# Query products ahead of the scores in two steps of a head group

### What does this kernel compute?

```python
q_hk = (hidden_q @ Wq.T).reshape(b, s, H, K)
q_big = jnp.einsum('bshk,hkq->bshq', q_hk, w_kc_q)
q_r = jnp.einsum('bshq,hqr->bhsr', q_big, W_qr)
k_r = jnp.einsum('bld,hdr->bhlr', kv_rope, W_kr)
scores = jnp.einsum('bhsr,bhlr->bhsl', q_r, k_r)
attn = jax.nn.softmax(scores, axis=-1)
ctx_c = jnp.einsum('bhsl,bld->bhsd', attn, kv_rope)
ctx_lat = jnp.einsum('bhsd,hkd->bshk', ctx_c, w_kc_kv)
out = ctx_lat.reshape(b, s, H * K) @ Wo.T
```

### What was edited?

In a step that has `qp` tiles (steps 5 and 6 of groups 0, 1 and 2), these come first on TensorE and ScalarE and in the order of the banks. On VectorE their low parts, which stood behind the low part of `ptr`, come right behind the maximum of the step's scores. The low parts of the previous step's `wo2`, which stood between the maximum and the reciprocal, come behind the low part of `ptr` in these steps; elsewhere they stay. The name `into` is the list of the step's `qp` tiles.

```diff
@@ attention_step
-    return order
+    return sorted(order, key=lambda x: x[0] != "qp")
@@ VectorE's loop
+            def values_low(n):
+                for y in attention_step(n):
+                    if y[0] == "wo2":
+                        fold_low1(y)
+
             for n in range(STEPS):
                 u = 16 * (n % 4)
                 for x in attention_step(n):
...
-                        if n > 0:
-                            for y in attention_step(n - 1):
-                                if y[0] == "wo2":
-                                    fold_low1(y)
+                        into = [y for y in attention_step(n) if y[0] == "qp"]
+                        for y in into:
+                            fold_low1(y)
+                        if n > 0 and not into:
+                            values_low(n - 1)
                             step_lags(n - 1)
...
+                        if into and n < NB * G1:
+                            values_low(n - 1)
+                            step_lags(n - 1)
...
-                    elif x[0] != "wo2":
+                    elif x[0] not in ("wo2", "qp"):
                         fold_low1(x)
```

### What did one profiled run look like?

One profiled execution on the slowest core, in us unless ns is written; L12 is line 12 of the kernel. 1 busy time (PEld: TensorE's weight loads), 2 busy tenths in 40 slices (PEclk: granted clock), 3 DMA queues, 4 the chain that ended last, 5 costly groups with the idle time before them and its releaser, 6 DMA issues.

```text
span 565.9 us, 7788 instructions
## 1 busy us (share of the span) xinstructions
PE 538.2 (95%) x2922; PEld 431.8 (76%) x2922; DVE 360.6 (64%) x732; ACT 272.8 (48%) x507; POOL 153.5 (27%) x178
## 2 busy tenths in 40 slices
PE   5999999999899999999999989989999999999997
PEld 2665766867688877799789778779987877777775
DVE  4588479968879995665475478778756343454400
ACT  5875303268857245564464363544245544663200
POOL 6240200310837023221021136200022423595000
PEclk9999999999999999999999999999999999999999
DMA  8430233070070120501320020301005341210001
GB/s 350 196 149 1 93 131 147 28 272 1 0 283 7 51 109 16 235 1 20 139 94 1 1 93 1 142 1 52 1 1 196 125 159 51 63 41 1 2 37 38
DMA packets 7381, 47.09 MB, mean 83 GB/s; under 512 B 816, under 2 KB 1072, under 8 KB 4272
## 3 DMA queue, kind: packets, MB, share of 16 engines
q1 hardware_dynamic: 7344, 46.59, 21.6%
HBM read 45.54 MB, written 1.05 MB: 82 GB/s over the span
## 4 chain that ended last, share of the span: by engine, by line
PE 60%; DVE 26%; ACT 7%; issue 4%; DMA 1%; SPq 0%; POOL 0%; DVEq 0%; ACTq 0%
PE bank L470 12%; PE bank L472 11%; PE bank L471 10%; PE bank L559 3%; PE bank L684 2%; DVE STG L1900 2%; PE bank L809 2%; PE bank L1021 2%; PE bank L1022 2%; PE bank L1020 2%; PE bank L772 2%; PE bank L733 2%; DVE CONST L1583 2%; PE bank L481 1%; DMA STG<-in_wq 1%
## 5 line engine op out<-in xcount | busy, mean ns | idle before, releaser
L2023 POOL TENSOR_SCALAR PW<-PW,CONST 128x256 f32<-128x256 f32 x64 | 29.8, 479 | 117.3 <-DVE CONST L1801 108.3
L1962 POOL TENSOR_TENSOR RING<-STG,RING 128x512 fp32r<-128x512 f32 (+1 forms) x27 | 31.6, 1199 | 79.4 <-DVE NX L1477 40.9
L1900 DVE TENSOR_TENSOR STG<-STG,bank 128x512 f32<-128x512 f32 x33 | 22.5, 682 | 33.1 <-ACT STG L1387 33.0
L470 PE MATMUL bank<-XT,RING 128*128 128x512 f32 (+1 forms) x104 | 38.3, 368 | 2.3 <-DVE STG L1900 1.4
L1991 POOL TENSOR_SCALAR STG<-STG,CONST 128x512 f32<-128x512 f32 x24 | 19.5, 833 | 73.5 <-DVE CONST L1591 73.5
L1319 ACT ACTIVATE PW<-bank,CONST 128x256 f32<-128x256 f32 x32 | 15.2, 474 | 50.3 <-DVE CONST L1787 50.3
L472 PE MATMUL bank<-XT,RING 128*128 128x512 f32 (+1 forms) x104 | 37.2, 357 | 0.0
L471 PE MATMUL bank<-XT,RING 128*128 128x512 f32 (+1 forms) x104 | 37.1, 357 | 0.0
L684 PE MATMUL bank<-FCT,XT 128*128 128x512 f32 x128 | 31.5, 397 | 0.7 <-ACT HB L1225 0.5
L712 PE MATMUL bank<-PJT,HT 128*128 128x512 f32 x128 | 30.4, 393 | 0.3 <-issue 0.3
L470 PE MATMUL bank<-WO,CC 128*128 128x512 f32 x64 | 26.4, 413 | 4.1 <-DVE CC L1424 2.6
(11 more groups left out here) (311 smaller groups left out, 1597.2 us busy)
## 6 DMA issues: line engine op xcount, KB each, us to landing
STG<-in_queries SPq DMA_DIRECT2D x4, 2176.0 KB, 8.3
STG<-in_mlp SPq DMA_DIRECT2D x11, 704.0 KB, 4.1
STG<-in_values SPq DMA_DIRECT2D x4, 1280.0 KB, 6.7
STG<-in_fc SPq DMA_DIRECT2D x4, 1024.0 KB, 5.9
STG<-in_pj SPq DMA_DIRECT2D x4, 1024.0 KB, 4.8
STG<-in_fold_qk SPq DMA_DIRECT2D x1, 2048.0 KB, 11.8
STG<-in_fold_vo SPq DMA_DIRECT2D x1, 2048.0 KB, 7.5
WDF<-in_wd SPq DMA_DIRECT2D x2, 1024.0 KB, 6.9
```

Of the source, the lines that this page charges most:

```text
L470: pe.matmul(o, w[0], m[0], start=start, stop=False, skip_group_check=shared)
L1900: dve.tensor_tensor(hh[k % 2], sg[k % 2], bank[bank_of[x] + 1][:, :], ALU.mult).then_inc(*freed(x))
L1962: last = pool.tensor_tensor(dst[:, s], raw[:, s], high[:, s].bitcast(F32), ALU.subtract)
L2023: last = pool.tensor_scalar(pw[:, b % 4, i, :], pw[:, b % 4, i, :], mxs[:, u + 4 + i:u + 5 + i], 1.0, ALU.mult, ALU.mult)
```

### How fast was the old version?

| | before |
|---|---|
| median of 3 runs | 569.62 us (568.33 to 570.19) |
| profiled execution: time, span | 567.9 us, 565.9 us |
| TensorE matmul busy | 538.2 us (95%) |
| VectorE busy | 360.6 us (64%) |
| ScalarE busy | 272.8 us (48%) |
| GpSimd busy | 153.5 us (27%) |
| TensorE on the chain that ended last | 60% |
| VectorE on that chain | 26% |

### What was predicted before the run?

The prediction took TensorE to bound the kernel where the change acts: new waits of 2.7 us in groups 1 and 2, 5.4 us, less 1.6 us of old waits, 3.8 us net, gave 573.4 us, range 570.3 to 575.6.

### Faster or slower?

Run time went up by 1.2%.

| | before | after |
|---|---|---|
| median of 6 runs | 569.31 us (567.81 to 570.19) | 576.12 us (575.44 to 577.35) |
| ratio, 95% interval | | 1.0125 (1.0107 to 1.0143) |
| profiled execution: time, span | 567.9 us, 565.9 us | 575.44 us, 573.5 us |
| mean granted clock of TensorE | 1.000 | 0.994 |

The change makes the kernel 1.25% slower. The ratio is that of the mean times, which differ by 7.1 us; the medians differ by 6.8 us. All six runs of after have a mean granted clock between 0.990 and 0.994.

What follows compares the result with a forecast made beforehand.

Steps and rivals of the forecast that it cites:

- the forecast 3.8: Net loss in us over the kernel: 5.4 us of new TensorE waits less 1.6 us of old waits swallowed.
- What bounds the kernel here: Where the change acts, TensorE bounds the kernel; its waits for VectorE are few and short, the largest group 1.6 us.
- The length of the wait: At the third query product in groups 1 and 2, TensorE stands some 2.7 us each, 5.4 us together.
- That group 0 stays out of it: Group 0 has no WO splits in steps 5 and 6, so the 2.7 us wait falls only in groups 1 and 2.
- The old waits that the new ones were to swallow: Two waits for low parts of WO, 1.6 us, one probably before the output product at 334.77; swallowed by the new waits.
- TensorE is busy again at once behind it, so nothing is won back later: Behind the new waits in groups 1 and 2, TensorE works on at once; the 3.8 us net loss stays.
- The strongest way to the other side: Third query product comes later, bank free in time, shorter step 6 removes old waits: 1.6 us less, 568.0 us; no own chance.

### Why was the prediction wrong: the wait was right, the slow clock behind it was missing?

The prediction said 573.4 us (570.3 to 575.6) and slower with a chance of 0.71; measured were 576.12 us. The direction was right, the loss of 7.1 us was nearly twice the forecast 3.8.

The main cause of the 7.1 us: a result that feeds another product holds one of eight PSUM banks until VectorE has made its low part (a split). The change lets VectorE make the splits of the WO folds (the folded value and output weights) behind the split of the transposed probabilities instead of under the exponentials, and their banks are wanted eight tiles later by the third and fourth query product. TensorE stands 2.43 us there in group 1 and 2.43 us in group 2 of the four head groups, and each time its clock falls to one half some 2 us after the wait.

- What bounds the kernel here, TensorE and the banks it waits for: right. With VectorE's order of before put back alone the kernel took 570.39 us, ratio 1.0038 to before instead of 1.0125; with six tiles of each of the two groups dealt to other banks, and VectorE's order as in the change, 568.94 us, ratio 1.0022. So it is the pairing of late splits with these banks, not the order of products as such. Late WO splits alone, put into the kernel before, gave 571.68 us, ratio 1.0068.
- The length of the wait, forecast at 2.7 us twice: nearly right, 2.43 us twice. That group 0 stays out of it was right.
- The old waits that the new ones were to swallow, 1.6 us for the banks of WO: they were not swallowed. One of the two (0.9 us) lies in group 3, behind the change, and stayed; the other, in front of an output product of group 2, is 0.59 us where it was 0.65. What went away is a wait of 0.9 us for a query split, which the prediction did not count. From the WO folds of group 1 to that output product TensorE waited 1.6 us before and 5.5 us after; that the net 3.9 us meets the forecast's 3.8 is in part luck.
- The step that failed is "TensorE is busy again at once behind it, so nothing is won back later": the stretch behind the wait was priced at nothing. TensorE is busy there, but at half speed: the granted clock is 0.50 for some 3 us in each group, and the work between two scores takes 5.20 us where it takes 3.54 us at full clock, 3.3 us more in both groups together. With the wait filled by ten matmuls whose results nothing reads, the kernel took 573.31 us, the clock stayed at 1.00, and the profiled span was 571.1 us instead of 573.5 us. So the slow clock cost 2.4 us of the span; 0.6 us of what TensorE lost is hidden, because at full clock it comes earlier to another late WO split (0.28 us of new wait in each group). The Trainium skill, "TensorE: Matmul & The Clock Gate", Terms, prices throttled time with the share of pulses that are not passed. By that share the windows at a lowered clock give an estimate of 1.7 us in each group; the trace agrees, 1.66 and 1.63 us. The run with the filled wait shows that a loss of TensorE's work is not yet a loss of the kernel's time.
- A second term was missing: the third and fourth query product each use 64 rows of TensorE and ran as a pair in 0.90 us. Their two banks are now freed 0.6 us apart, and they take 1.46 us, 1.1 us more in both groups together. The Trainium skill, "TensorEngine Tiling (Array Packing)", Key Properties, says that such tiles can work in parallel; the trace agrees, 0.90 us for the two where both banks are free.
- The strongest way to the other side, banks free in time and 568.0 us, did not come about: TensorE arrived at the third query product when forecast, at 282.2 us in group 1, where the scores of step 6 stood before (282.31).
- The sum of what the two traces show between the WO folds of group 1 and the output product of group 2: 3.9 us of waits, 3.3 of half clock, 1.1 of parted pairs, 8.3 us against 8.2 measured there. After was 0.6 us ahead when that stretch began; 0.4 of it stood already at the first query products (216.55 against 216.95 us), ahead of every step that the change touches.

With VectorE's order put back alone, 2.2 us remained: 1.1 us of the parted pairs, and 1.0 us in group 0, where a context product now stands eight tiles behind the first query product and waits for its late split. What stays open: about 0.4 us with the other banks and 0.5 us with the late WO splits alone, for which the lines name no cause.

### What carries over to other kernels?

Where buffers go round in turn, moving the instruction that frees one is a change to the producer that comes a full round later: count the round, and see who stands there. Price a new wait of a few microseconds on TensorE with what may follow it, a stretch at half clock, and look at the granted clock of the stretch behind the wait, not at its mean over the span (0.994 here). A late release can be nearly harmless if the bank goes to a tile that comes later: with the tiles dealt to other banks the loss was 1.2 us instead of 7.1.

### What did the runs show of the hardware?

TensorE's clock fell not in the wait but some 2 us after it, when the engine had long been busy again: the wait of group 1 ended at 284.64 us, the clock was 1.00 until 286.50 us, 0.50 from 287.00 to 290.00 us. With ten matmuls in the wait it stayed at 1.00 (286.50 to 290.50 us).

Behind waits of 1.74 us (late WO splits alone) it stayed at 1.00 in the profiled execution; of the seven runs of that kernel one had a mean clock of 0.994 and took 575.3 us, the others 0.997 to 1.000 and 571.3 to 572.3 us. Where the clock fell in that one run is not shown. The kernel before moves too: of its 22 runs 17 had a mean clock of 0.999 or 1.000 and took 567.5 to 568.8 us, five had 0.997 and took 569.5 to 570.3 us. So one and the same program may or may not pay for a lower clock; in the kernel before that is some 2 us, as much as the smaller differences between the experiments.
